# Windowed group-norm attention on eight cores: statistics summed in two parts, weights scaled in the order of the products, fill and projection split moved

## The chip, the cores and the metric

The kernel runs on the 8 cores of one Trainium2 chip. Each core has a tensor engine (PE), a vector engine (DVE), a scalar engine (ACT), GpSimd (POOL) and a queue engine (SP) that issues the transfers. The time is that of the slowest core, in device microseconds (us). No core waits for another.

## The reference

```python
x = x + _L0_conv_ref(_gn(x), w_qkv, w_proj, b_proj)       # x: (4, 32, 98, 384)

def _gn(v, G=32, eps=1e-05):                              # 32 groups of 12 channels
    g = v.reshape(B_, H_, W_, G, C_ // G)
    m = jnp.mean(g, axis=(1, 2, 4), keepdims=True)
    s = jnp.var(g, axis=(1, 2, 4), keepdims=True)
    return ((g - m) / jnp.sqrt(s + eps)).reshape(v.shape)

# _L0_conv_ref: 12 heads of 32; causal over T = 32, for each of the 98 positions
qkv = (x @ w_qkv.T).reshape(B, T, N, 3, H, hd)
attn = jnp.einsum('bhnqd,bhnkd->bhnqk', q, k) * scale     # then masked, then softmax
out = jnp.einsum('bhnqk,bhnkd->bhnqd', attn, v)
return out @ w_proj.T + b_proj
```

## The kernel before, in words

Two cores share a batch. Each loads all of its batch for the statistics, and computes 49 of the 98 positions, 1568 tokens. Channels lie on the 128 partitions in KC = 3 chunks, so a group of 12 channels is four partitions.

**Loading and statistics.** SP brings x in 12 pieces (L267): four blocks of the core's own tokens (3 x 384 and 416 columns in each chunk), then eight pieces of the other half, 1024 down to 336 columns wide. The weights of k, q, v and of the projection follow (L270). DVE takes a record (bn_stats, L533) of every part of a piece, 22 parts in all, and aggregates the 22 records at the end (`mv`, L537). Four small operations make three `moments` of a partition (L567 to L571), PE sums them over a group with the matrix `member` (L294), and DVE makes `var` and `mean` (L575 to L578). POOL raises var to -1/2 (`rstd`, L651). While this goes on PE runs matmuls without a use (`keep_awake`, L370): one after each of four pieces (`AWAKE`), and two behind the group sum.

**Exact products.** Every fp32 operand is split into a high part in fp32r and a low rest. A product is three passes: high x with high w, low x with high w, high x with low w (`PASSES`). ACT makes the high part of x for each block (L443) and POOL the low part (L649). The normalisation is folded into the weights: ACT writes `w_hi` = rstd * w (L449), DVE the rest `w_lo` (L525), in the steps of the table `W_STEPS`. The mean goes through the products too, as two extra columns (`BIAS_N`) in front of the first block; DVE splits it (L544, L546). What stands in those columns of a product is the bias, which DVE takes out (`keep_bias`, L515 and L517) for ACT to use. Behind the last block lie 96 fill columns of the mean (`FILL_N`), which the product of the last v tile reads.

**Products and slots.** The prologue on PE is `PROLOGUE`: three products of k and three of q for block 0, and the last tile of v. A product writes one of four accumulator banks (`ACCS`), so it waits for the keep of the product four places before (`kept`). ACT's `keep` copies a product out of its bank: for k twice, with the bias (`k_pair`, L420), for q once (L416), for v once (L411). Then come 15 slots: slot t attends tile t - 2 (L361), scores tile t (L343) and runs two or three products (`FILLS`). From scores to attention a tile passes DVE (mask and peak, L476, L478), POOL (`shift`, L612), ACT (exponential, L428), DVE (sum and inverse, L483 to L487), POOL (`normalise_p`, L619), DVE (`turn_p`, L495). ACT and DVE split the attended tile (L436, L502) for the projection products "y", the first of which stands in slot 9. The projection's own weights are split once: high part on ACT (L451) ahead of its first keep, low part on POOL (L653).

Each engine runs its instructions in the order in which they are written; semaphores join them.

## Time and profile before

| | us |
|---|---|
| median of 3 runs (lowest, highest) | 130.91 (130.83, 131.32) |
| the profiled execution | 131.79 |
| its span on the slowest core (core 5) | 130.0 |
| spans of the eight cores | 127.1 to 130.0 |
| PE, DVE, POOL, ACT busy on core 5 | 107.6, 75.3, 58.7, 52.2 |

The span goes from a core's first to its last instruction; the time of the execution is a little longer. PE's busy time counts matmuls whose ends are modelled. In the views, a row gives start and length in us, the engine, the line, the operation, what is written and read, and how many instructions it stands for; in brackets is how long the engine had been idle and what ended that. "PEld" is PE's loading of weights. "PEclk" is the granted clock as a share of full speed, 1.00 for 2.4 GHz and 0.50 for 1.2 GHz.

### The profile page before, as it was taken

The page shows a single profiled execution, that of the slowest core. Times are in us where ns is not written, and L with a number is a line of the kernel's source. Part 1 is how long each engine was busy: PE and PEld are TensorE (multiplying, and loading weights), DVE is VectorE, ACT ScalarE, POOL GpSimd, SP SyncE. Part 2 cuts the span into 40 slices and gives each one's busy share as a digit, 9 for nine tenths or more (in the row PEclk, how much of TensorE's full clock was granted, in tenths as well). Part 3 has the DMA queues.
Part 4 walks back from the last instruction along what each step waited for, and adds up shares of the span by engine and source line. Part 5 has one row for each costly group of instructions (what it writes and reads, how often), then busy time and mean ns, then how long its engine had stood idle before and what let it go on. Part 6 is the DMA issues. An engine that isn't in the chain of part 4 may idle for free.

```text
span 130.0 us, 3863 instructions; the slowest of 8 cores (127.1 to 130.0 us)
## 1 busy us (share of the span) xinstructions
PE 107.6 (83%) x1645; PEld 96.5 (74%) x1645; DVE 75.3 (58%) x166; ACT 52.2 (40%) x96; POOL 58.7 (45%) x59
## 2 busy tenths in 40 slices
PE   0010096999499999999999999999999999999990
PEld 0010042698398898989899999999999999897990
DVE  1086897689503355837465464646367768877242
ACT  4064300597555817435563436664431413121000
POOL 6069920106200297637373737272727364671000
PEclk9999999999959999999999999999999999999999
DMA  3999999900000000000000000000000022004053
GB/s 79 233 291 303 313 320 325 326 20 0 0 0 5 15 0 5 3 5 0 5 5 0 5 0 5 0 8 0 5 0 5 0 92 95 8 0 187 17 230 131
DMA packets 3377, 9.88 MB, mean 76 GB/s; under 512 B 512, under 2 KB 1440, under 8 KB 3360
## 3 DMA queue, kind: packets, MB, share of 16 engines
q1 hardware_dynamic: 3360, 9.64, 23.1%
q8 instruction: 13, 0.21, 0.6%
q14 instruction: 4, 0.03, 0.1%
HBM read 7.18 MB, written 2.41 MB: 74 GB/s over the span
## 4 chain that ended last, share of the span: by engine, by line
PE 69%; DMA 10%; DVE 8%; SPq 5%; ACT 4%; issue 2%; POOL 0%; DVEq 0%; ACTq 0%
PE acc L330 25%; PE acc L325 18%; PE acc L327 14%; DMA x_all<-in_x 10%; PE o_bank L361 7%; PE s_bank L343 6%; SPq L267 5%; ACT w_hi L449 3%; DVE x_lo L546 2%; DVE w_lo L525 1%; DVE raw L533 1%; DVE pT_pair L495 1%; DVE mv L537 1%; ACT k_pair L420 1%; DVE x_all L508 1%
## 5 line engine op out<-in xcount | busy, mean ns | idle before, releaser
L612 POOL TENSOR_TENSOR probs<-probs,peak 128x384 f32<-128x384 f32 (+1 forms) x13 | 10.8, 832 | 29.4 <-DVE peak L478 29.4
L619 POOL TENSOR_TENSOR p_pair<-probs,inv_pair 128x768 f32<-128x768 f32 (+1 forms) x13 | 19.3, 1482 | 8.3 <-DVE inv_pair L487 5.9
L476 DVE TENSOR_TENSOR probs<-s_bank,mask 128x384 f32<-128x384 f32 (+1 forms) x13 | 7.2, 556 | 22.6 <-PE s_bank L343 22.6
L330 PE MATMUL acc<-x_hi,w_hi 128*128 128x384 f32 (+2 forms) x72 | 17.8, 356 | 2.2 <-ACT k_pair L420 1.8
L420 ACT ACTIVATE k_pair<-acc,k_bias,parity 128x384 f32<-128x384 f32 (+1 forms) x24 | 14.8, 675 | 7.2 <-PE acc L330 4.7
L330 PE MATMUL acc<-x_hi,w_lo 128*128 128x384 f32 (+2 forms) x72 | 17.3, 350 | 0.0
L330 PE MATMUL acc<-x_lo,w_hi 128*128 128x384 f32 (+2 forms) x72 | 17.2, 348 | 0.0
L533 DVE BATCH_NORM_STATS2 raw<-x_all 128x6 f32<-128x384 f32 (+5 forms) x22 | 11.9, 595 | 7.2 <-DMA x_all<-in_x 7.2
L330 PEld LDWEIGHTS acc<-x_hi,w_hi 128*128 128x128 f32 x72 | 13.2, 193 | 3.7 <-ACT k_pair L420 2.6
L625 POOL TENSOR_TENSOR x_all<-x_all,v_bias 128x384 f32<-128x384 f32 (+1 forms) x13 | 13.2, 1015 | 3.0 <-ACT x_all L411 3.0
L411 ACT COPY x_all<-acc 128x384 f32<-128x384 f32 (+1 forms) x13 | 6.2, 480 | 20.4 <-PE acc L325 20.4
L330 PEld LDWEIGHTS acc<-x_lo,w_hi 128*128 128x128 f32 x72 | 13.6, 195 | 0.1
L330 PEld LDWEIGHTS acc<-x_hi,w_lo 128*128 128x128 f32 x72 | 13.6, 194 | 0.0
L370 PE MATMUL acc<-p_pair 128*128 128x384 f32 x12 | 7.0, 747 | 7.3 <-DVE raw L533 7.3
L495 DVE STREAM_TRANSPOSE pT_pair<-p_pair 128x768 f32<-128x768 f32 (+1 forms) x13 | 12.6, 968 | 0.5 <-POOL p_pair L619 0.5
L649 POOL TENSOR_TENSOR x_lo<-x_all,x_hi 128x1152 fp32r<-128x1152 f32 (+1 forms) x4 | 9.5, 2402 | 4.0 <-ACT x_hi L443 4.0
L508 DVE SCALAR_TENSOR_TENSOR x_all<-acc,b_in,x_all 128x384 f32<-128x384 f32 (+1 forms) x12 | 7.4, 618 | 6.4 <-PE acc L327 6.4
L436 ACT CAST oT_hi<-o_bank 128x384 fp32r<-128x384 f32 (+1 forms) x13 | 6.0, 461 | 12.6 <-PE o_bank L361 12.3
L483 DVE TENSOR_REDUCE total<-probs 128x12 f32<-128x384 f32 (+1 forms) x13 | 7.2, 552 | 5.9 <-ACT probs L428 5.9
L325 PE MATMUL acc<-w_hi,x_hi 128*128 128x384 f32 x39 | 10.4, 375 | 0.0
L370 PEld LDWEIGHTS acc<-p_pair 128*128 128x128 f32 x12 | 3.1, 280 | 9.6 <-DVE raw L533 8.8
L361 PEld LDWEIGHTS o_bank<-pT_pair,x_all 64*32 64x32 f32 (+1 forms) x600 | 7.2, 105 | 3.9 <-issue 3.3
(60 smaller groups left out, 176.3 us busy)
## 6 DMA issues: line engine op xcount, KB each, us to landing
w_raw<-in_w SPq DMA_DIRECT2D x4, 576.0 KB, 14.7
x_all<-in_x SPq DMA_DIRECT2D x3, 576.0 KB, 7.3
out<-x_all SPq DMA_DIRECT2D x3, 576.0 KB, 2.8
x_all<-in_x SPq DMA_DIRECT2D x2, 512.0 KB, 11.8
x_all<-in_x SPq DMA_DIRECT2D x1, 624.0 KB, 10.6
out<-x_all SPq DMA_DIRECT2D x3, 208.0 KB, 1.9
x_all<-in_x SPq DMA_DIRECT2D x2, 256.0 KB, 12.2
x_all<-in_x SPq DMA_DIRECT2D x1, 240.0 KB, 12.5
```

The source lines that it names most:

```text
L325: mm = pe.matmul(dst, xs[xi][:, k, at:at + P], ws[wi][:, 2, k, :], **flags)
L327: mm = pe.matmul(dst, ws[wi][:, 3, k, e * P:(e + 1) * P], oT[i % OTS][xi][:, k, 0:n], **flags)
L330: mm = pe.matmul(dst, ws[wi][:, KINDS.index(kind), k, e * P:(e + 1) * P], xs[xi][:, k, last - n:last], **flags)
L361: mm = pe.matmul(o_bank[HD * h:HD * h + HD, r, c * HALF:c * HALF + wide], v_of(t)[at, head * HD:(head + 1) * HD], pT_pair[t % 2][at, head, ...
L370: pe.matmul(acc[0][:, 0:C], idle[:, 0:P], idle[:, :], start=True, stop=True)
L420: a = act.activation(k_pair[i % 2][:, e, 0:BLOCK_N[i] // T, slot, :], src.rearrange("p (n k) -> p n k", k=T), ACT.Identity, bias=k_bias[:, ...
L495: dve.transpose(pT_pair[t % 2][0:n].rearrange("p h s t -> p (h s t)"), p_pair[t % 2][0:n].rearrange("p h s k -> p (h s k)")).then_inc(p_re ...
L533: dve.bn_stats(raw[:, STATS_AT[i] + n, :], x_all[:, at:at + wide // parts]).then_inc(raw_done, 1)
L612: pool.tensor_tensor(p, p, peak[0:n, t % 2, :].unsqueeze(2).to_broadcast([n, H, T]), ALU.subtract).then_inc(shifted, 1)
L619: pool.tensor_tensor(p_pair[t % 2][0:n], probs[t % 2][0:n].unsqueeze(2).to_broadcast([n, H, PAIR, T]), inv_pair[0:n, t % 2].unsqueeze(3).t ...
L625: pool.tensor_tensor(v_of(t)[0:n, :], v_of(t)[0:n, :], v_bias[0:n, :], ALU.subtract).then_inc(v_biased, 1)
L649: pool.tensor_tensor(xs[1][:, :, at], piece(x_all, b), xs[0][:, :, at], ALU.subtract).then_inc(x_split, 1)
```

## The change

- The statistics are aggregated in two parts: the first 19 records behind piece 8, the last 3 at the end. PE sums both over the groups into one bank, each with its own copy of `member`, scaled by the part's share (`shares`, made by POOL at the start). EPS is added in the first part.
- `AWAKE` covers six pieces instead of four, and two keep-awake matmuls of 128 columns stand between the two group sums, behind the last record.
- `W_STEPS` goes by product, all chunks at a time: eight steps instead of twelve. On DVE, `keep_bias` of the first two products stands between them.
- The fill columns are split by POOL behind `rstd`, and only the last v tile waits for them.
- The projection's high part moves on ACT from ahead of the prologue's keeps to the end of slot 1, its low part on POOL from behind `rstd` to the end of slot 2.

```diff
-AWAKE = range(PIECES - 7, PIECES - 3)
-W_STEPS = [("k", k, 0, P) for k in range(KC)] + [("k", k, P, C - P) for k in range(KC)]
-W_STEPS += [(kind, k, 0, C) for kind in "qv" for k in range(KC)]
+AWAKE = range(PIECES - 7, PIECES - 1)
+EARLY = STATS_AT[-4]
+EARLY_SHARE = PIECE_AT[-4] / PIECE_AT[-1]
+W_STEPS = [("k", slice(0, 1), slice(0, P)), ("k", slice(1, KC), slice(0, P))]
+W_STEPS += [(kind, slice(0, KC), slice(e * P, (e + 1) * P)) for kind in "kq" for e in range(KC) if (kind, e) != ("k", 0)]
+W_STEPS += [("v", slice(0, KC), slice(0, C))]
...
-    return next(n + 1 for n, (w_kind, w_k, first, wide) in enumerate(W_STEPS)
-                if (w_kind, w_k) == (kind, k) and first <= column < first + wide)
+    return next(n + 1 for n, (w_kind, chunks, at) in enumerate(W_STEPS)
+                if w_kind == kind and chunks.start <= k < chunks.stop and at.start <= column < at.stop)
...
                     pe.wait_ge(x_split, (TILE[i][0] if kind == "v" else i) + 1)
-                    pe.wait_ge(mean_split, 1 if kind in "kq" else 2)
+                    pe.wait_ge(mean_split, 1)
+                if unit == ("v", LAST, 0):
+                    pe.wait_ge(fill_split, 1)
                 for s, (xi, wi) in enumerate(PASSES):
                     for k in range(KC):
                         if kind in "qkv":
@@ -364,21 +377,26 @@
                                            start=True, stop=True, tile_position=(HALF * r, HD * h))
                 mm.then_inc(attended, 1)
-            def keep_awake(steps):
+            def keep_awake(steps, wide=C):
                 for _ in range(steps):
-                    pe.matmul(acc[0][:, 0:C], idle[:, 0:P], idle[:, :], start=True, stop=True)
+                    pe.matmul(acc[0][:, 0:wide], idle[:, 0:P], idle[:, 0:wide], start=True, stop=True)
             pe.wait_ge(member_ready, 3)
             pe.wait_ge(idle_cleared, 1)
             pe.wait_ge(first_mean, 1)
-            over_groups(ref_ps, first_mv[:, 0:1]).then_inc(ref_summed, 1)
+            over_groups(ref_ps, member, first_mv[:, 0:1], start=True, stop=True).then_inc(ref_summed, 1)
             for i in AWAKE:
                 pe.wait_ge(raw_done, STATS_AT[i])
                 keep_awake(1)
+            pe.wait_ge(shares_ready, 2)
             pe.wait_ge(moments_ready, 1)
-            over_groups(group_ps, moments[:, :]).then_inc(group_summed, 1)
+            over_groups(group_ps, shares[0], moments[0][:, :], start=True, stop=False)
+            pe.wait_ge(raw_done, STATS_AT[-1])
+            keep_awake(2, P)
+            pe.wait_ge(moments_ready, 2)
+            over_groups(group_ps, shares[1], moments[1][:, :], start=False, stop=True).then_inc(group_summed, 1)
             keep_awake(2)
             for unit in PROLOGUE:
                 product(unit)
...
                 act.copy(xs[0][:, :, own_tokens(b)], piece(x_all, b)).then_inc(x_hi, 1)
             act.wait_ge(rstd_ready, 1)
-            for kind, k, first, wide in W_STEPS:
-                n, at = KINDS.index(kind), slice(first, first + wide)
+            for kind, k, at in W_STEPS:
+                n = KINDS.index(kind)
                 act.wait_ge(w_loaded[kind], 16)
                 act.activation(ws[0][:, n, k, at], w_raw[:, n, k, at], ACT.Copy, scale=rstd[:, :]).then_inc(w_hi, 1)
-            act.wait_ge(w_loaded["p"], 16)
-            act.copy(ws[0][:, 3, :, :], w_raw[:, 3, :, :]).then_inc(wp_hi, 1)
             for unit in PROLOGUE:
                 keep(unit)
             for t in range(SLOTS):
...
                 for unit in units[1:]:
                     keep(unit)
+                if t == 1:
+                    act.wait_ge(w_loaded["p"], 16)
+                    act.copy(ws[0][:, 3, :, :], w_raw[:, 3, :, :]).then_inc(wp_hi, 1)
         @block.vector
...
@@ -533,16 +553,28 @@
                     dve.bn_stats(raw[:, STATS_AT[i] + n, :], x_all[:, at:at + wide // parts]).then_inc(raw_done, 1)
             def aggregate(dst, parts, done):
-                dve.wait_ge(raw_done, parts)
-                dve.bn_aggr(dst[:, :], raw[:, 0:parts, :].rearrange("p i e -> p (i e)")).then_inc(done, 1)
-            def split_mean(at, step):
-                hi, lo = (e[:, :, at] for e in xs)
-                wide = mean[:, :].unsqueeze(2).to_broadcast([P, KC, at.stop - at.start])
-                dve.wait_ge(group_step, step)
+                dve.wait_ge(raw_done, parts.stop)
+                dve.bn_aggr(dst[:, :], raw[:, parts, :].rearrange("p i e -> p (i e)")).then_inc(done, 1)
+            def take_moments(i, parts, eps):
+                mv, to = mvs[i], moments[i]
+                aggregate(mv, parts, aggregated)
+                dve.wait_ge(aggregated, i + 1)
+                dve.tensor_tensor(to[:, 0:1], mv[:, 0:1], ref[:, :], ALU.subtract).then_inc(moments_step, 1)
+                dve.tensor_tensor(to[:, 1:2], ref[:, :], mv[:, 0:1], ALU.subtract).then_inc(moments_step, 1)
+                if eps:
+                    dve.tensor_scalar(mv[:, 1:2], mv[:, 1:2], eps, None, ALU.add).then_inc(moments_step, 1)
+                dve.wait_ge(moments_step, 3 if i == 0 else 5)
+                dve.scalar_tensor_tensor(to[:, 2:3], to[:, 0:1], to[:, 0:1], mv[:, 1:2], ALU.mult, ALU.add).then_inc(moments_ready, 1)
+            def split_mean():
+                hi, lo = (e[:, :, 0:BIAS_N] for e in xs)
+                wide = mean[:, :].unsqueeze(2).to_broadcast([P, KC, BIAS_N])
+                dve.wait_ge(group_step, 2)
...
@@ -556,34 +588,29 @@
                 dve.wait_ge(x_loaded[i], 16)
                 local_stats(i)
                 if i == 0:
-                    aggregate(first_mv, STATS[0], first_mean)
+                    aggregate(first_mv, slice(0, STATS[0]), first_mean)
                 if i == NB:
                     dve.wait_ge(ref_summed, 1)
                     dve.tensor_copy(ref[:, :], ref_ps).then_inc(ref_kept, 1)
-            dve.wait_ge(ref_kept, 1)
-            aggregate(mv, STATS_AT[-1], aggregated)
-            dve.wait_ge(aggregated, 1)
-            dve.tensor_tensor(moments[:, 0:1], mv[:, 0:1], ref[:, :], ALU.subtract).then_inc(moments_step, 1)
-            dve.tensor_tensor(moments[:, 1:2], ref[:, :], mv[:, 0:1], ALU.subtract).then_inc(moments_step, 1)
-            dve.tensor_scalar(var[:, :], mv[:, 1:2], EPS, None, ALU.add).then_inc(moments_step, 1)
-            dve.wait_ge(moments_step, 3)
-            dve.scalar_tensor_tensor(moments[:, 2:3], moments[:, 0:1], moments[:, 0:1], var[:, :],
-                                     ALU.mult, ALU.add).then_inc(moments_ready, 1)
+                if STATS_AT[i + 1] == EARLY:
+                    dve.wait_ge(ref_kept, 1)
+                    take_moments(0, slice(0, EARLY), EPS / EARLY_SHARE)
+            take_moments(1, slice(EARLY, STATS_AT[-1]), None)
             dve.wait_ge(group_summed, 1)
             dve.tensor_copy(group[:, :], group_ps).then_inc(group_step, 1)
             dve.wait_ge(group_step, 1)
             dve.scalar_tensor_tensor(var[:, :], group[:, 0:1], group[:, 1:2], group[:, 2:3], ALU.mult, ALU.add).then_inc(var_ready, 1)
             dve.tensor_tensor(mean[:, :], group[:, 0:1], ref[:, :], ALU.add).then_inc(group_step, 1)
-            split_mean(slice(0, BIAS_N), 2)
+            split_mean()
             dve.wait_ge(rstd_ready, 1)
-            split_w_lo(range(3 * KC))
+            split_w_lo(range(4))
             dve.wait_ge(parity_ready, QUADS * PAIR)
             keep_bias(PROLOGUE[0])
-            split_w_lo(range(3 * KC, len(W_STEPS)))
-            split_mean(slice(BIAS_N + OWN_TOKENS, BIAS_N + OWN_TOKENS + FILL_N), 3)
-            for unit in PROLOGUE[1:2 * KC]:
+            split_w_lo(range(4, 6))
+            keep_bias(PROLOGUE[1])
+            split_w_lo(range(6, len(W_STEPS)))
+            for unit in PROLOGUE[2:2 * KC]:
                 keep_bias(unit)
...
+            pool.wait_ge(member_ready, 3)
+            for i, share in enumerate((EARLY_SHARE, 1 - EARLY_SHARE)):
+                pool.tensor_scalar(shares[i][:, :, :], member[:, :, :], share, None, ALU.mult).then_inc(shares_ready, 1)
...
                 pool.tensor_tensor(xs[1][:, :, at], piece(x_all, b), xs[0][:, :, at], ALU.subtract).then_inc(x_split, 1)
             pool.wait_ge(var_ready, 1)
             pool.tensor_tensor(rstd[:, :], var[:, :], minus_half[:, :], ALU.pow).then_inc(rstd_ready, 1)
-            pool.wait_ge(wp_hi, 1)
-            pool.tensor_tensor(ws[1][:, 3, :, :], w_raw[:, 3, :, :], ws[0][:, 3, :, :], ALU.subtract).then_inc(wp_split, 1)
+            fills = [e[:, :, BIAS_N + OWN_TOKENS:BIAS_N + OWN_TOKENS + FILL_N] for e in xs]
+            means = mean[:, :].unsqueeze(2).to_broadcast([P, KC, FILL_N])
+            pool.wait_ge(group_step, 2)
+            pool.tensor_copy(fills[0], means).then_inc(fill_hi, 1)
+            pool.wait_ge(fill_hi, 1)
+            pool.tensor_tensor(fills[1], means, fills[0], ALU.subtract).then_inc(fill_split, 1)
             for t in range(TILES):
                 shift(t)
...
                     pool.wait_ge(v_bias_spread, 16)
                     bias_v(LAST)
+                if t == 2:
+                    pool.wait_ge(wp_hi, 1)
+                    pool.tensor_tensor(ws[1][:, 3, :, :], w_raw[:, 3, :, :], ws[0][:, 3, :, :], ALU.subtract).then_inc(wp_split, 1)
```

DVE, from the last pieces to the group sum, before (`raw` are the records, `mv` mean and variance of a partition):

```order
L533 BN_STATS raw<-x_all 128x6 [waits x_loaded8]
L533 BN_STATS raw<-x_all 128x6 [waits x_loaded9]
L533 BN_STATS raw<-x_all 128x6 [waits x_loaded10]
L533 BN_STATS raw<-x_all 128x6 [waits x_loaded11]
L537 BN_AGGR mv<-raw 128x2 [waits raw_done,ref_kept]
L567 TENSOR_TENSOR moments<-mv,ref 128x1 [waits aggregated]
L568 TENSOR_TENSOR moments<-ref,mv 128x1
L569 TENSOR_SCALAR var<-mv 128x1
L571 SCALAR_TENSOR_TENSOR moments<-moments,var 128x1 [waits moments_step]
```

and in the change:

```order
L553 BN_STATS raw<-x_all 128x6 [waits x_loaded8]
L557 BN_AGGR mv<-raw 128x2 [waits raw_done,ref_kept]
L564 TENSOR_TENSOR moments<-mv,ref 128x1 [waits aggregated]
L565 TENSOR_TENSOR moments<-ref,mv 128x1
L567 TENSOR_SCALAR mv<-mv 128x1
L569 SCALAR_TENSOR_TENSOR moments<-moments,mv 128x1 [waits moments_step]
L553 BN_STATS raw<-x_all 128x6 [waits x_loaded9]
L553 BN_STATS raw<-x_all 128x6 [waits x_loaded10]
L553 BN_STATS raw<-x_all 128x6 [waits x_loaded11]
L557 BN_AGGR mv<-raw 128x2 [waits raw_done]
L564 TENSOR_TENSOR moments<-mv,ref 128x1 [waits aggregated]
L565 TENSOR_TENSOR moments<-ref,mv 128x1
```

An aggregate and its small operations now stand ahead of the last three pieces as well as behind them.

PE from the first group sum to the prologue, in the change (`share` are the scaled matrices, `p_pair` stands for the cleared tile that keep-awake reads). Before, four rows of 128x384 stood ahead of the one sum of `moments`:

```order
L304 MATMUL o_bank<-first_mv,member 128x1 [waits first_mean,idle_cleared,member_ready]
L383 MATMUL acc<-p_pair 128x384 [waits raw_done] x6
L304 MATMUL o_bank<-moments,share 128x3 [waits moments_ready,shares_ready]
L383 MATMUL acc<-p_pair 128x128 [waits raw_done]
L383 MATMUL acc<-p_pair 128x128
L304 MATMUL o_bank<-moments,share 128x3 [waits moments_ready]
L383 MATMUL acc<-p_pair 128x384 x2
```

DVE in the prologue, before:

```order
L525 SCALAR_TENSOR_TENSOR w_lo<-w_raw,rstd,w_hi 128x384 [waits w_hi,w_loaded_q] x3
L517 TENSOR_SCALAR k_bias<-parity,acc 128x2 [waits acc_done,parity_ready]
L525 SCALAR_TENSOR_TENSOR w_lo<-w_raw,rstd,w_hi 128x384 [waits w_hi,w_loaded_v] x3
L544 CAST x_hi<-mean 128x3x96 [waits group_step]
L546 TENSOR_TENSOR x_lo<-mean,x_hi 128x3x96 [waits group_step]
L517 TENSOR_SCALAR k_bias<-parity,acc 128x2 [waits acc_done] x2
L515 TENSOR_SCALAR bias<-acc 128x1 [waits acc_done] x3
```

and in the change:

```order
L545 SCALAR_TENSOR_TENSOR w_lo<-w_raw,rstd,w_hi 128x3x128 [waits w_hi,w_loaded_k] x2
L537 TENSOR_SCALAR k_bias<-parity,acc 128x2 [waits acc_done,parity_ready]
L545 SCALAR_TENSOR_TENSOR w_lo<-w_raw,rstd,w_hi 128x3x128 [waits w_hi,w_loaded_q] x2
L537 TENSOR_SCALAR k_bias<-parity,acc 128x2 [waits acc_done]
L545 SCALAR_TENSOR_TENSOR w_lo<-w_raw,rstd,w_hi 128x3x128 [waits w_hi,w_loaded_q]
L545 SCALAR_TENSOR_TENSOR w_lo<-w_raw,rstd,w_hi 128x1152 [waits w_hi,w_loaded_v]
L537 TENSOR_SCALAR k_bias<-parity,acc 128x2 [waits acc_done]
L535 TENSOR_SCALAR bias<-acc 128x1 [waits acc_done] x3
```

The second k_bias stands ahead of the last q and of v, and the fill is gone from this engine.

## Rows read from the trace of the kernel before

**Rows 1.** The page, busy us, share of the span, instructions of each engine:

```profile
PE 107.6 (83%) x1645; PEld 96.5 (74%) x1645; DVE 75.3 (58%) x166; ACT 52.2 (40%) x96; POOL 58.7 (45%) x59
```

**Rows 2.** The cores: span and mean granted clock:

```profile
core 5: 130.0 us, clock 0.987
...
core 7: 128.7 us, clock 1.000
```

**Rows 3.** The chain of waits, cores 5 and 7: start, length, engine, written, line:

```profile
40.26 0.66 PE s_bank L343 x45
...
39.01 0.66 PE s_bank L343 x45
```

**Rows 4.** The timeline of core 5, prologue:

```profile
24.16 5.23 ACT L449 ACTIVATE w_hi<-w_raw,rstd 128x128 fp32r<-128x128 f32 x12 [10.18 <-POOL rstd L651]
...
24.70 0.93 PE L330 MATMUL acc<-x_hi,w_hi 128*128 128x386 f32 x3 [0.28 <-ACT w_hi L449]
...
26.53 0.69 PE L330 MATMUL acc<-x_hi,w_hi 128*128 128x386 f32 x3
...
28.12 0.69 PE L330 MATMUL acc<-x_hi,w_hi 128*128 128x386 f32 x3
...
30.34 1.22 ACT L420 ACTIVATE k_pair<-acc,k_bias,parity 128x384 f32<-128x384 f32 x2
30.51 2.94 POOL L653 TENSOR_TENSOR w_lo<-w_raw,w_hi 128x1152 fp32r<-128x1152 f32 x1 [6.39 <-ACT w_hi L451]
...
31.07 2.70 DVE L546 TENSOR_TENSOR x_lo<-mean,x_hi 128x288 fp32r<-128x288 f32 x1
...
31.61 0.47 PEld L330 LDWEIGHTS acc<-x_hi,w_hi 128*128 128x128 f32 x3 [0.45 <-ACT k_pair L420]
...
34.01 2.37 ACT L420 ACTIVATE k_pair<-acc,k_bias,parity 128x384 f32<-128x384 f32 x4 [2.45 <-DVE k_bias L517]
...
35.30 1.27 PE L330 MATMUL acc<-x_hi,w_hi 128*128 128x386 f32 x3 [1.83 <-ACT k_pair L420]
```

**Rows 5.** Windows of cores 5 and 2: busy us, PEclk, DMA share, GB/s:

```profile
36.00:37.00 1.00, 1.00 (x4) 1.00 (x4) 0.00 (x0) 1.00 (x3) 0.00 (x0) 0.50 0.00 0
...
23.00:24.00 1.00, 1.00 (x2) 0.65 (x3) 0.80 (x5) 0.00 (x0) 0.50 (x1) 0.50 0.93 327
```

**Rows 6.** Groups by form, core 5: busy us, mean ns, idle before:

```profile
L612 POOL TENSOR_TENSOR probs<-probs,peak 128x384 f32<-128x384 f32 x12 | 10.0, 833 | 28.9 <-DVE peak L478 28.9
...
L525 DVE SCALAR_TENSOR_TENSOR w_lo<-w_raw,rstd,w_hi 128x384 fp32r<-128x384 f32 x6 | 3.3, 613 | 0.4 <-ACT w_hi L449 0.4
L449 ACT ACTIVATE w_hi<-w_raw,rstd 128x384 fp32r<-128x384 f32 x6 | 3.1, 601 | 0.0
...
L451 ACT CAST w_hi<-w_raw 128x1152 fp32r<-128x1152 f32 x1 | 1.1, 1138 | 0.0
```

**Rows 7.** The timeline of core 7, PE, first product:

```profile
25.00 0.94 PE L330 MATMUL acc<-x_hi,w_hi 128*128 128x386 f32 x3 [0.28 <-ACT w_hi L449]
```

**Rows 8.** Core 5, slots 3 and 5: timeline of POOL, then the chain:

```profile
58.69 0.83 POOL L612 TENSOR_TENSOR probs<-probs,peak 128x384 f32<-128x384 f32 x1 [2.24 <-DVE peak L478]
...
68.44 0.65 PE o_bank L361 x45
```

**Rows 9.** The timeline of core 5, DVE, statistics:

```profile
7.82 0.23 DVE L537 BATCH_NORM_AGGREGATE first_mv<-raw 128x2 f32<-128x18 f32 x1
...
20.12 1.03 DVE L533 BATCH_NORM_STATS2 raw<-x_all 128x6 f32<-128x384 f32 x2 [0.34 <-DMA x_all<-in_x]
21.26 0.75 DVE L537 BATCH_NORM_AGGREGATE mv<-raw 128x2 f32<-128x132 f32 x1
```

**Rows 10.** The timeline of core 5, PE, keep-awake and group sum:

```profile
16.08 5.49 PE L370 MATMUL acc<-p_pair 128*128 128x384 f32 x8 [7.33 <-DVE raw L533]
22.65 0.38 PE L294 MATMUL o_bank<-moments,member 128*128 128x3 f32 x2 [1.08 <-DVE moments L571]
22.89 1.54 PE L370 MATMUL acc<-p_pair 128*128 128x384 f32 x4
```

18 lines of the change are left out of this document (11 added, 7 removed).

## The prediction, made before the changed kernel was run

> **What bounds the kernel now.** I read the page first, then the cores, then the chain of waits, then the timelines of the engines up to 46 us and at two later slots. PE is busy for 107.6 us, 83% of the span, DVE for 58% and POOL for 45% [rows 1]: nothing is to be had from the totals of DVE and POOL, only from holes of PE. The cores say what "slowest" means [rows 2]: core 5 spans 130.0 us with a mean granted clock of 0.987, core 7 spans 128.7 at 1.000. The reader should look for the first scores in each chain: at 40.26 us on core 5 and 39.01 on core 7 [rows 3]. 130.0 - 40.26 = 89.74 and 128.7 - 39.01 = 89.69: behind the first scores both cores take 89.7 us, and what differs lies ahead of them. So I predict the start of the first scores and add 89.7.
>
> Around the span lie 131.79 - 130.0 = 1.79 us in the profiled execution. The median of the runs, 130.91, is 0.88 below the profiled 131.79.
>
> **The hole in the prologue.** The prologue is seven products on PE: three of k, three of q, and the fill tile of v. On core 5 the second begins at 26.53 and the third at 28.12 [rows 4], so a product takes 1.59 us at full rate. The fifth waits 0.45 us for a k_pair (31.61). The sixth starts at 35.30 after 1.83 us of empty PE. The rows ahead of it say why: ACT's keep at 34.01 had waited 2.45 us for k_bias, and k_bias of the second product stands on DVE behind all low halves of the weights and behind the low half of the fill, which took 2.70 us (31.07 to 33.77). POOL's low half of the projection weights ran from 30.51 to 33.45, and DVE's op ended 0.32 us behind it: for most of its 2.70 us it stood still. After the hole the granted clock is 0.50 [rows 5], the lower level of 1.2 GHz, and the last two products take 40.26 - 35.30 = 4.96 us where two at 1.59 take 3.2.
>
> Here a rule is worth weighing. "SBUF — State Buffer", section "Who interferes with whom", in the Trainium skill says that a VectorE instruction with two SBUF inputs and a GpSimd instruction that reads SBUF exclude each other for a whole instruction. The trace agrees, with 2.70 us for an op of 288 columns.
>
> **1. Weights in product order.** On ACT twelve scalings become eight, and the 1.14 us cast leaves the prologue. w_hi begins at 24.16 [rows 4]. Five scalings of 384 columns at 0.60, two narrower ones at 0.4 and 0.5, and one of 1152 priced like the cast at 1.14 [rows 6] make 5.0 us; successive ones overlap by 0.1 (twelve took 5.23), so they end near 28.6. Before, ACT's keeps could not begin until 30.34. On DVE k_bias of the first product follows four low halves (0.4, 0.5 and twice 0.61, from about 25 on), that of the second two more, and the fill (2.70 and its cast) is gone. Then come the last of q and the whole of v, at most three times 0.61. So k_bias of the third is kept near 31.1. ACT's three keeps of k, 1.22 us each [rows 4], then end at 29.8, 31.0 and 32.3; PE wants them at the start of products five, six and seven, at 31.3, 32.9 and 34.5. All are in time. The last q is kept 0.8 us ahead of the scores. All seven products then run without a hole: 24.70 + 1.83 (the first, which still waits for w_hi) + 6 x 1.59 = 36.07, and with 0.1 to the scores 36.17. Against 40.26 that is -4.1 us on core 5, some 1.7 of it the half clock that goes with the hole. On core 7, whose first product starts at 25.00 [rows 7], the same sum gives 36.47 against 39.01: -2.5 us.
>
> **2. The fill on POOL.** It is one cast and one subtract of 288 columns behind the power op. No row shows them; a 384-column subtract takes 0.83 us there [rows 6], so the pair takes 0.6 to 1.7 us from 24.2 on. Nothing waits for the fill before the seventh product. But DVE's first low halves, with two SBUF inputs, want to run from 24.7. Held until 25.6, the first would end at 25.9 and the next, of two chunks, at 26.4, where PE wants them at 26.0 and 26.2. I take +0.2 us, between 0 (they do not meet) and +0.5. By the rule above it is the upper part of that, without it nothing.
>
> **3. The projection split.** ACT's cast now stands ahead of the split of attention 0 and puts it off by at most 1.14 us; PE reads its low half one slot later. The low half on POOL (at most 2.94) falls into the 2.24 us in which POOL sat idle ahead of the shift at 58.69 [rows 8] and puts that off by at most 0.7. The shift feeds the attention that PE begins at 68.44 [rows 8], 9.7 us on. DVE's ops in those slots read PSUM and one SBUF operand. Both cost nothing; without POOL's idle time the price would be up to 2.9 us in one slot.
>
> **4. Statistics ahead.** The last aggregate goes from 22 parts (0.76 us) to 3, and one of 3 took 0.23 [rows 9]; with the added constant gone (0.07) the tail is 0.60 shorter. But the early half stands on DVE ahead of three pieces. Between 0.23 at 3 parts and 0.76 at 22, one of 19 takes 0.67, and with the four small ops, as in the tail of before (21.15 to 22.65 with PE's start), it is near 1.36 us. DVE had been idle only 0.34 us from there to the end [rows 9]. So the last part ends 1.0 us later, and the moments 0.4 later.
>
> PE is later still. It now has six long keep-awake matmuls ahead of the group sum, not four, and two short ones. The four long ones took 16.08 to 21.57 (eight records, 0.64 us apart); the two behind the sum took 1.54 us for four records, 0.385 each [rows 10]. The granted clock reads 1.00 in both stretches, yet the one pitch is nearly twice the other, so until about 21 us the array still ran slow. The fifth and sixth at the fast pitch end at 21.36 + 2 x 0.77 = 22.9; then 0.24 for the early sum and four short records at 0.15 to 0.24: the group sum starts near 23.75, where it started at 22.65. That is **+1.1 us** on core 5. On core 7 everything from the group sum on was 0.3 later [rows 7] while the first pieces that start these matmuls come as early, so I take +0.7. The floor is +0.4 (PE never late), the ceiling +2.0 (fifth and sixth still slow).
>
> **Sum.** Core 5: 40.26 - 4.1 + 0.2 + 1.1 = 37.5, span 127.2. Core 7: 39.01 - 2.5 + 0.2 + 0.7 = 37.4, span 127.1. With 1.79 around it the profiled execution would be at 129.0. The median stood 0.88 lower; part of that is likely a core that lost no clock, which has nothing to get back. I take 0.3 of it: **128.7 us**, 1.7% below 130.91.
>
> **Rivals.** (a) PE's keep-awake queue stays hidden and the moments come last: 0.6 us less, 128.1, or 127.5 with the full 0.88. For it: the pace of PE rose somewhere near 21 us, and short records may be shorter than I think. 20%.
> (b) No gain: the hole stays. k_bias of the third product now stands behind the wait for the second product and behind all of v. If it came past 33 us, product seven would wait as before, and the clock would fall with it. That needs 2 us more on DVE than my sum and gives 130.4 to 131. 7%.
> (c) Slower: PE's array runs slow through the six long matmuls and into the products. Core 2 shows it, with a granted clock of 0.50 at 23 to 24 us [rows 5], when PE had waited for the group sum. Before, that was hidden, as the products waited for biases later on; now they are the path. The long ones cost 0.9 over my sum and each slow product 1.3 to 1.6. From two slow products on it is 128.7 + 0.9 + 2.6 = 132.2. Against it: the change leaves PE hardly idle from 16 us to the products. 5%. "TensorE: Matmul & The Clock Gate", section "What's actually happening", in the Trainium skill has the array at the lower rate by default and after idling; core 2's 0.50 agrees.
> My forecast has the other 68%, with a spread of its own from 127.9 to 129.6.
>
> **Numbers.** About 0.5%, 0.65 us, is what a measurement of this kernel can tell from no change. Faster than 130.26: my case and (a), 0.88. Same: (b), 0.07. Slower: (c), 0.05. The range takes in the bounds of the two unknown prices and (a): 127.3 to 130.1.
>
> **What would show it.** Right: first scores at 37 to 37.5 us on the late cores; no wait for k_pair over 0.3 us in the prologue; a granted clock of 1.00 from 24 to 40 us; the last part of the statistics 0.8 to 1.0 us later than before, and the group sum behind PE's own short matmuls, not behind the moments; no PE gap next to POOL's projection split. Wrong: a PE hole past 30 us, a clock of 0.50 in the first products, or a new PE gap at the attentions of slots 3 to 5.

## The result, and the profile after

The changed kernel takes **129.25 us** (median of 4 runs, 128.99 to 129.64), beside 130.87 for the kernel before (4 runs, 130.74 to 131.32): ratio 0.9873, 95% interval 0.9833 to 0.9912. Forecast were 128.7 us, 127.3 to 130.1. The profiled execution took 129.64, with a span of 127.8 on core 5. Medians and ratios here and below count the executions in which no die stood at a lower clock and which lie within 1.5% of the kernel's fastest (two of six for e6, five of ten for e5, all but one for e1, e3 and e12).

The cores (span, mean granted clock) answer to [rows 2]:

```profile
core 0: 126.0 us, clock 1.000
core 1: 125.1 us, clock 1.000
...
core 5: 127.8 us, clock 0.999
core 6: 126.1 us, clock 1.000
core 7: 127.4 us, clock 1.000
```

The chain of waits of cores 5 and 7, as [rows 3]:

```profile
36.93 0.66 PE s_bank L356 x45
...
36.47 0.66 PE s_bank L356 x45
```

The first scores come 3.33 us earlier on core 5 and 2.54 on core 7. But 127.8 - 36.93 = 90.87 and 127.4 - 36.47 = 90.93: behind them both take 1.1 to 1.2 us more than the 89.7 of before. So there are two things to find: what the prologue gave, and who took 1.2 us behind it.

The timeline of core 5 in the prologue, as [rows 4, 9, 10]:

```profile
15.62 7.31 PE L383 MATMUL acc<-p_pair 128*128 128x384 f32 x12 [6.76 <-DVE raw L553]
...
19.23 0.67 DVE L557 BATCH_NORM_AGGREGATE mv<-raw 128x2 f32<-128x114 f32 x1
...
20.40 1.47 DVE L553 BATCH_NORM_STATS2 raw<-x_all 128x6 f32<-128x432 f32 x3
...
21.91 0.24 DVE L557 BATCH_NORM_AGGREGATE mv<-raw 128x2 f32<-128x18 f32 x1
...
22.44 0.22 DVE L569 SCALAR_TENSOR_TENSOR moments<-moments,mv 128x1 f32<-128x1 f32 x1
...
22.77 0.28 PE L304 MATMUL o_bank<-moments,share 128*128 128x3 f32 x2
...
22.91 0.69 PE L383 MATMUL acc<-p_pair 128*128 128x128 f32 x4
...
23.43 0.28 PE L304 MATMUL o_bank<-moments,share 128*128 128x3 f32 x2
...
24.78 0.42 POOL L686 CAST x_hi<-mean 128x288 fp32r<-128x288 f32 x1
24.85 4.48 ACT L467 ACTIVATE w_hi<-w_raw,rstd 128x128 fp32r<-128x128 f32 x8 [10.88 <-POOL rstd L682]
25.28 0.67 POOL L688 TENSOR_TENSOR x_lo<-mean,x_hi 128x288 fp32r<-128x288 f32 x1
...
25.39 2.17 DVE L545 SCALAR_TENSOR_TENSOR w_lo<-w_raw,rstd,w_hi 128x128 fp32r<-128x128 f32 x4 [0.73 <-ACT w_hi L467]
25.40 0.92 PE L343 MATMUL acc<-x_hi,w_hi 128*128 128x386 f32 x3 [0.29 <-ACT w_hi L467]
...
29.24 3.45 ACT L438 ACTIVATE k_pair<-acc,k_bias,parity 128x384 f32<-128x384 f32 x6
```

The reader should see four things. PE waits for nothing after 25.40: the hole ahead of the sixth product is gone. The second moments are complete at 22.66, yet the group sum starts at 23.43: PE's own queue holds it, twelve records of long matmuls until 22.93 and the short ones behind. POOL's subtract of the fill and DVE's first low half, both with two SBUF inputs, show as busy together from 25.39 to 25.95 (what that hides is told with the fill below), and PE waits for neither. ACT is done with w_hi at 29.33 and goes straight to the keeps.

And the 1.2 us: PE on core 5 in slot 2 (the last column in brackets is the idle time before and what the profile names for it):

```profile
48.35 0.68 PE L338 MATMUL acc<-w_hi,x_lo 128*128 128x384 f32 x3
48.87 0.69 PE L338 MATMUL acc<-w_lo,x_hi 128*128 128x384 f32 x3
50.40 0.77 PE L343 MATMUL acc<-x_hi,w_hi 128*128 128x384 f32 x3 [0.84 <-ACT x_all L429]
```

Between the product of v tile 1 (L338) and the next product of q (L343) PE stands still for 0.84 us. Cores 3, 4, 6 and 7 have the same hole (0.85, 0.77, 0.31, 0.86); cores 0, 1 and 2 don't, and take 89.8 us behind the first scores.

### The profile page after: what moved, and what is told of

The parts are those of the page before. It is cut to its first block, busy times and chain, and to the rows that moved or that the text cites. A ratio compares the mean times of both kernels' runs of the same rounds, so it can differ in the third digit from the quotient of the medians.

```text
span 127.8 us, 3878 instructions; the slowest of 8 cores (125.1 to 127.8 us)
## 1 busy us (share of the span) xinstructions
PE 108.1 (85%) x1655; PEld 96.8 (76%) x1655; DVE 73.0 (57%) x164; ACT 51.4 (40%) x92; POOL 60.5 (47%) x63
## 4 chain that ended last, share of the span: by engine, by line
PE 82%; DMA 8%; DVE 4%; issue 1%; ACT 1%; SPq 1%; POOL 0%
PE acc L343 31%; PE acc L338 18%; PE acc L340 14%; DMA x_all<-in_x 8%; PE o_bank L374 7%; PE acc L383 6%; PE s_bank L356 6%; DVE raw L553 2%; SPq L277 1%; DVE pT_pair L515 1%; DVE x_all L528 1%; POOL rstd L682 0%; ACT oT_hi L454 0%; ACT x_all L429 0%; ACT w_hi L467 0%
## 5 line engine op out<-in xcount | busy, mean ns | idle before, releaser
L639 POOL TENSOR_TENSOR probs<-probs,peak 128x384 f32<-128x384 f32 (+1 forms) x13 | 10.8, 832 | 32.2 <-DVE peak L498 32.2
L343 PE MATMUL acc<-x_hi,w_hi 128*128 128x384 f32 (+2 forms) x72 | 17.2, 346 | 1.1 <-ACT x_all L429 0.8
L343 PE MATMUL acc<-x_hi,w_lo 128*128 128x384 f32 (+2 forms) x72 | 16.9, 342 | 0.0
L343 PE MATMUL acc<-x_lo,w_hi 128*128 128x384 f32 (+2 forms) x72 | 16.8, 341 | 0.0
L383 PE MATMUL acc<-p_pair 128*128 128x384 f32 (+1 forms) x20 | 9.5, 625 | 6.8 <-DVE raw L553 6.8
L343 PEld LDWEIGHTS acc<-x_hi,w_hi 128*128 128x128 f32 x72 | 12.9, 188 | 2.3 <-ACT x_all L429 1.1
L343 PEld LDWEIGHTS acc<-x_lo,w_hi 128*128 128x128 f32 x72 | 13.2, 189 | 0.1
L343 PEld LDWEIGHTS acc<-x_hi,w_lo 128*128 128x128 f32 x72 | 13.1, 189 | 0.0
L515 DVE STREAM_TRANSPOSE pT_pair<-p_pair 128x768 f32<-128x768 f32 (+1 forms) x13 | 12.6, 968 | 0.5 <-POOL p_pair L646 0.5
L383 PEld LDWEIGHTS acc<-p_pair 128*128 128x128 f32 x20 | 4.6, 259 | 10.4 <-DVE raw L553 8.6
L434 ACT ACTIVATE x_all<-acc,bias 128x384 f32<-128x384 f32 (+1 forms) x12 | 7.1, 588 | 9.0 <-PE acc L343 7.1
## 6 DMA issues: line engine op xcount, KB each, us to landing
x_all<-in_x SPq DMA_DIRECT2D x1, 624.0 KB, 10.6
```

Source lines behind the costliest of these rows:

```text
L343: mm = pe.matmul(dst, ws[wi][:, KINDS.index(kind), k, e * P:(e + 1) * P], xs[xi][:, k, last - n:last], **flags)
L383: pe.matmul(acc[0][:, 0:wide], idle[:, 0:P], idle[:, 0:wide], start=True, stop=True)
L515: dve.transpose(pT_pair[t % 2][0:n].rearrange("p h s t -> p (h s t)"), p_pair[t % 2][0:n].rearrange("p h s k -> p (h s k)")).then_inc(p_re ...
L639: pool.tensor_tensor(p, p, peak[0:n, t % 2, :].unsqueeze(2).to_broadcast([n, H, T]), ALU.subtract).then_inc(shifted, 1)
```

## The experiments

Two explanations of the hole, with the names that the expectations use. **Theory A**: PE waits for ACT's copy of v out of its bank, which the projection's cast (L484) has put off. **Theory C**: PE's instructions are brought in by blocks, and PE gets to the next block before it is there. What speaks for C are small transfers that no instruction of the program issues. The page lists them (queue, packets, MB, share of the DMA engines):

```profile
q8 instruction: 13, 0.21, 0.7%
```

The windows of core 5, then of core 0, show one each (columns as in [rows 5]; 33 GB/s for 0.5 us is 16.5 KB):

```profile
47.00:47.50 0.50, 0.50 (x62) 0.50 (x57) 0.06 (x1) 0.50 (x3) 0.36 (x1) 1.00 0.17 33
...
42.00:42.50 0.50, 0.50 (x5) 0.50 (x4) 0.41 (x1) 0.00 (x0) 0.50 (x1) 1.00 0.13 33
```

On the cores with the hole the transfer begins 10.5 to 11.0 us behind the first scores, on those without at 6.0. In the kernel before seven of eight cores had the late transfer and no hole. Counted in the program (a weight load and a matmul are two instructions, four in float32, a wait is one), that q product begins at PE's instruction 683 before the change and at 704 after it. A third theory, of the clock, concerns what the keep-awake matmuls are for.

### Is it the position in PE's stream?

**e3**, the kernel before with

```diff
             over_groups(ref_ps, first_mv[:, 0:1]).then_inc(ref_summed, 1)
+            for _ in range(5):
+                pe.matmul(acc[1][:, 0:1], idle[:, 0:P], idle[:, 0:1], start=True, stop=True)
```

> The kernel before with five matmuls of one column more on PE at 8.5 us, where PE is idle: 20 PE instructions more, nothing else. Theory C: PE's stream goes on to the unloaded stretch one product earlier, and a hole of 0.3 to 0.9 us opens in slot 2 behind the product of v 1; 0 to 1.2 us, ratio 1.000 to 1.009. It may be smaller than in the change, as the prologue of the kernel before runs 2 to 4 us slower. Theory A: nothing moves, no hole, ratio 1.000.

Measured: ratio to before 1.002 (0.9984 to 1.0056). In the profile the hole stands on cores 4 and 7, with 90.83 and 90.74 us behind the first scores, and exactly these two have the late transfer (at +10.6 and +10.9); the other six take 89.7 to 89.9. This kernel has nothing of the change, and no cast in slot 1. Core 4:

```profile
51.68 0.59 PE L330 MATMUL acc<-x_hi,w_hi 128*128 128x384 f32 x2 [0.58 <-ACT x_all L413]
```

**e4**, the whole change with the projection split back ahead of ACT's first keep and behind POOL's fill:

```diff
-                if t == 1:
-                    act.wait_ge(w_loaded["p"], 16)
-                    act.copy(ws[0][:, 3, :, :], w_raw[:, 3, :, :]).then_inc(wp_hi, 1)
```

> The whole change, but the projection split back in the prologue: the cast on ACT ahead of its keeps, the low half on GpSimd behind the fill. Theory C: the hole in slot 2 stays, 90.9 us behind the first scores on most cores. Theory A: the hole goes, 89.7 us. Apart from that, GpSimd's 2.4 us of low half now meets VectorE's low halves of q and v, each waiting for the other: k_bias of the third product up to 2.4 us later, which PE has 0.9 us of slack for; first scores 0 to 1.5 us later than with the whole change. Ratio 0.985 to 1.000 under C, 0.978 to 0.992 under A.

Measured: 129.56 us, ratio 0.9892 (0.9826 to 0.9958). The hole stays, on cores 0, 2, 3 and 4 (0.50 to 0.59), again those with the late transfer. Theory A falls: the cast is not in slot 1 here. And the split costs next to nothing in the prologue: from the first product to the first scores it is by the timeline 11.51 us on every core, where the change has 11.46. That is not because nothing met. On core 5 POOL's low half and DVE's k_bias of the third product stand like this:

```profile
29.53 3.26 POOL L688 TENSOR_TENSOR w_lo<-w_raw,w_hi 128x1152 fp32r<-128x1152 f32 x1 [4.51 <-ACT w_hi L469]
30.17 2.65 DVE L535 TENSOR_SCALAR k_bias<-parity,acc 128x2 f32<-128x2 f32 x1
```

The k_bias took 2.65 us, where it takes 0.23 in the change, and ended 0.03 us behind POOL. Only k_bias of the third product, which PE needs last, was left to be hit: ACT's k_pair of it was done at 34.15, and PE came to the seventh product at 34.29.

**e5**, the change with the same five small matmuls.

> The changed kernel with five more one-column float32 matmuls in the wait for the last quarters, that is 20 more instructions on TensorE ahead of everything after it; nothing else is different, and the five take under 0.5 us of a wait of several. Theory C (TensorE's instructions come in blocks of 16 KB, and one transfer of a block falls where the stream passes from the v1 product to the q product in slot 2): the pass moves 20 instructions later in the stream and the boundary now falls ahead of the v1 product or in it. The hole of 0.8 us ahead of the q product is gone; either none is left (the time behind the first scores back at 89.7 to 90.0 us on all cores, span about 1.0 below that of the change, 126.8) or it stands one product earlier, ahead of v1, with the same 1.2 us. Theory A (the hole is TensorE waiting for ScalarE's copy of v1): same hole at the same product, 90.9 us behind the first scores.

Measured: ratio to before 0.9975 (0.9932 to 1.0019), so this alone took back most of what the change gave. The ten executions took 129.78 to 133.64 us, the profiled one 131.90, with core 3 alone at 130.1 and its clock at 0.999. On core 3, the only one with the late transfer, the hole did not vanish, it moved one product forward, ahead of v, as the second case of theory C says, and it was larger than the 1.2 us that I expected:

```profile
46.04 0.71 PE L356 MATMUL s_bank<-k_pair,x_all 64*32 64x64 f32 x48
49.42 0.76 PE L338 MATMUL acc<-w_hi,x_hi 128*128 128x384 f32 x3 [2.67 <-issue]
...
56.52 0.79 PE L338 MATMUL acc<-w_hi,x_hi 128*128 128x384 f32 x3 [0.73 <-issue]
```

Its first scores are at 35.90, so PE goes on at +13.5 us. In the change core 5 goes on at 50.40 - 36.93 = +13.5 too, and cores 3, 4 and 7 likewise (core 6 at +12.9). **Where the transfer is the late one, PE can go on some 13 to 13.5 us behind the first scores**, and the hole is as long as PE is early: in the change it is ready at +12.6, in this kernel at +10.8. It now comes again one slot later, since v begins at 704, 958 and 1212 and a slot has 254 instructions: cores 1, 2, 4, 5 and 6 have holes of 0.2 to 0.7 us in later slots.

The places can be counted in the traces too, as PE's weight loads, matmuls and separate waits are recorded in their order (by this count all places are five lower than in the program's). In the change, e3, e4, e7, e8 and e9 PE stands still behind its record 699 on every core that has the hole, whichever product that record belongs to. In e5 core 3 stands still behind records 699, 955, 1211 and 1467, and the other cores behind 1211, 1467 and 1723: 256 apart each time. A wait for another engine would stay with its product; this one stays with the place in PE's stream.

### Which part of the change does what?

**e7**, the kernel before with the statistics in two parts and the longer keep-awake (six long, two of 128 columns) alone:

> The kernel before with the statistics in two parts and the longer keep-awake alone (no product order, fill and projection split where they were). My sum of the prediction: the group sum comes 0.7 to 1.1 us later by TensorE's own matmuls on the cores where these bound it, and the hole between the k products stays, so 0.5 to 1.0 us slower than before unless the clock gives more back: where before had 0.50 for a stretch (cores 5 and 2) it is now 1.00, which returns 0.5 to 1 us there. So between -0.5 and +1.0 us against before. Theory C adds 1.2 us where the transfer falls in slot 2 at the pass to the q product: this kernel's stream has the same count as the change's, so the hole of 0.5 to 0.9 us stands there too on some cores, and the tail there is 90.7 to 91; without theory C the tail is 89.7 on all.

Measured: ratio 1.0033 (1.0003 to 1.0063). The cores are all at 0.997 to 1.000, and the two that in the profile of before came late to the first scores with half the clock (40.0 and 40.2 by the timeline, cores 0 and 5) are at 38.8 and 37.5. But cores 3, 4, 6 and 7 have the hole of slot 2, with 90.6 to 90.7 us behind the first scores. On the slowest core (7, at 129.6) the hole took 0.9 us of what the clock had given.

**e8**, the whole change with the fill on DVE, behind the low halves of v:

> The whole change, with the fill written by VectorE, behind the low halves of the bias and just ahead of where it next has work, instead of by GpSimd. The fill's own price: if the two on VectorE take 0.3 to 0.8 us and have cover (its next user is the v product of the last columns), the first scores stay where they were, 35.3 to 36.9, and the time is within 0.3 us of the change: the move to GpSimd gives nothing. If VectorE is late with the low halves of v, the v product or the one behind it waits by up to 0.8 us, and the time is 0.3 to 0.8 us more. Theory C leaves the hole in slot 2 as it is in the change, since TensorE's stream is the same.

Measured: 129.63 us, ratio 0.9922 (0.9894 to 0.995). From the first product to the first scores it is 11.46 to 11.50 us, as in the change. The two operations on DVE, core 5:

```profile
30.55 0.35 DVE L615 CAST x_hi<-mean 128x288 fp32r<-128x288 f32 x1
30.94 0.46 DVE L617 TENSOR_TENSOR x_lo<-mean,x_hi 128x288 fp32r<-128x288 f32 x1
```

The subtract that took 2.70 us beside POOL's projection split [rows 4] takes 0.46 without it. So the move of the fill gives nothing once the split is away; e4 shows the same of the split once the fill is away. With the product order, one of the two is enough.

What the product order gives by itself no run shows. An estimate from [rows 4]: with 0.46 us for the fill's low half instead of 2.70, everything behind it on DVE comes 2.24 us earlier, and the k_pair that let PE go on at 35.30 is there by 33.1, ahead of PE, which was free at 35.30 - 1.83 = 33.47. So breaking up the meeting of the fill and the split, in the old order of the weights, may close the hole as well. The order with neither of the two moved, and a move without the order, were not run.

**e1**, order, fill and split alone, with statistics and keep-awake (four long) as before:

```diff
-AWAKE = range(PIECES - 7, PIECES - 1)
+AWAKE = range(PIECES - 7, PIECES - 3)
```

> The change without its statistics part: one aggregate, one group sum, keep-awake as before the change; weights in product order, the fill on GpSimd and the projection split in slots 1 and 2 stay. Theory C (code): the new 0.84 us hole of PE in slot 2 comes where PE's instruction stream goes on to a stretch that is not loaded yet, and the 21 more PE instructions of the change moved that place one product forward. Then there is no hole here, the span behind the first scores is 89.7 us again on every core, and since PE's queue no longer puts the group sum off by 0.7 us the first scores come at 35.5 to 36.3 us on the late cores: span 125.2 to 126.2, ratio to the kernel before 0.970 to 0.978 (0.988 for the whole change). Theory A (ACT): PE waits for ACT's copy of v 1, which the moved projection cast put off. Then the hole stays: 1.2 us more, ratio 0.979 to 0.987.

**e2**, the whole change, but four long keep-awake matmuls and no short ones:

> The whole change, but four long keep-awake matmuls and no short ones, as before the change; the statistics stay in two parts. Theory C: 5 PE instructions more than before the change instead of 21, so no hole in slot 2 and 89.7 us behind the first scores. The group sum then waits for the moments, 0.4 to 0.7 us after those of the kernel before; first scores 0.2 to 0.7 us later than with the statistics as before. Ratio 0.973 to 0.982. Theory A: hole stays, ratio 0.982 to 0.99.

Measured: e1 128.90 us, ratio 0.9816 (0.977 to 0.9861); e2 130.29, ratio 0.9906 (0.9871 to 0.9941). Neither has a hole in slot 2 (the q product begins at 683 and 688), and both have lost something else: in every execution one to six of the eight cores stand at a mean clock of 0.97 to 0.99. In e2 the cores 0 and 2 reach the first scores at 38.87 and 38.98. Both kernels so missed the ratios that theory C alone gave them (0.970 to 0.978 and 0.973 to 0.982).

### The version without either loss

**e6** is e1 with two matmuls of 192 columns ahead of the group sum, and **e11** is the change with four long ones and two of 192:

```diff
+            pe.wait_ge(raw_done, STATS_AT[-1])
+            keep_awake(2, 192)
             pe.wait_ge(moments_ready, 1)
             over_groups(group_ps, member, moments[0][:, :], start=True, stop=True).then_inc(group_summed, 1)
```

> The steps of the product order, the fill on GpSimd and the split in the slots, without the statistics in two parts; of the keep-awake matmuls four long ones as before, and then, behind the last quarter and ahead of the group sum, two of 192 columns (8 more instructions). Theory C: the q product of slot 2 begins 13 instructions before its place in the change, so no hole there, 89.7 to 90.0 us behind the first scores on all cores. Theory of the clock: the granted clock fell to 0.50 at 22.5 us on three cores of the kernel that had the order alone, because TensorE had stood idle 1.2 to 2.3 us ahead of the group sum; two matmuls in that gap keep it up on all cores: clock 1.00, first scores at 35.3 to 36.5 on all, span 125 to 126.2, time 127.6 to 128.4, about 1.0 us less than the change. Against it (the clock falls for other reasons): at least one core at 0.50 for some us again, span 127, time 128.9.

Measured: ratio 0.9813 (0.978 to 0.9846), 128.13 us in the profiled execution, from two executions only; so four kernels were set side by side on one chip (e9 is the change itself, e10 is e6, e12 is e1):

> The changed kernel itself, again, on the chip of the three others, so that they stand side by side. 129.2 to 129.7 us, ratio to before 0.987 to 0.990; some cores have the hole ahead of the q product of slot 2, ending at 13.2 to 13.5 us behind the first scores.

> The kernel with order, fill and split of the change and two matmuls of 192 columns ahead of the group sum, again. Theory C with the theory of the clock: no hole, no dip of the clock, 128.1 to 128.6 us, 1.0 to 1.2 us less than the change on the same chip. If the first time of this kernel was luck of the two undisturbed runs that it had, it comes out within 0.4 us of the change.

> The changed kernel with four long keep-awake matmuls instead of six, and two of 192 columns instead of 128: 8 instructions fewer on TensorE. Theory C says more than that the hole goes: the block is there at about 13.3 us behind the first scores where its transfer is the late one, and the boundary is now four matmuls (0.7 us) into the q product of slot 2, reached at about 13.1: on cores with the late transfer the q product starts without a wait and loses 0 to 0.4 us inside, so the time behind the first scores is 89.8 to 90.3 instead of 90.9. TensorE's own queue ahead of the group sum is 1.5 us shorter, so the sum follows the moments, 0.3 to 1.0 us earlier on the cores that it bound: first scores 35.3 to 36.5, span up to 126.6, time 128.2 to 128.8. If the clock falls on a core (it did with four long ones and none ahead of the sum): 129 to 130.5.

> Order, fill and split of the change with the statistics and keep-awake of before, again. It lost the clock on three of eight cores in its first profile; if that is how it is, its median lies 0.3 to 0.8 us above the kernel with the two matmuls of 192 columns (128.6 to 129.2), with cores at a granted clock of 0.98 to 0.99 in nearly every execution. If not, the two are equal within 0.2 us.

| kernel | median us | ratio to before (95%) | moments | first scores | cores with the hole |
|---|---|---|---|---|---|
| e9, the change | 128.92 | 0.9829 (0.9788 to 0.987) | 22.37 | 36.26 | 2 |
| e11, change, 4 long + 2 of 192 | 128.52 | 0.9791 (0.9743 to 0.9839) | 22.35 | 35.96 | 0 |
| e10, e1 + 2 of 192 | 128.24 | 0.9761 (0.9726 to 0.9796) | 22.01 | 35.60 | 0 |
| e12, order, fill, split | 129.12 | 0.9861 (0.9807 to 0.9916) | 22.09 | 36.47 | 0 |

(Moments and first scores: mean over the eight cores of the profiled execution, by the timelines.) All six times of e10 (127.86 to 128.55) lie under all six of the change (128.71 to 129.91); the gain of 0.68 us is less than the 1.0 to 1.2 expected.

PE on core 7 of e12, which had its moments at 22.61, by the timeline:

```profile
15.87 4.49 PE L383 MATMUL acc<-p_pair 128*128 128x384 f32 x8 [7.71 <-DVE raw L548]
22.66 0.59 PE L304 MATMUL o_bank<-moments,member 128*128 128x3 f32 x2 [2.30 <-DVE moments L564]
23.11 2.91 PE L383 MATMUL acc<-p_pair 128*128 128x384 f32 x4
25.24 1.74 PE L343 MATMUL acc<-x_hi,w_hi 128*128 128x386 f32 x3
```

and its windows:

```profile
23.00:26.00 3.00, 3.00 (x7) 1.79 (x7) 1.89 (x8) 1.62 (x4) 1.61 (x3) 0.50 0.93 346
26.00:29.00 3.00, 3.00 (x11) 3.00 (x10) 1.07 (x3) 2.86 (x5) 0.00 (x0) 0.50 0.05 16
```

The same for core 3 of e10, whose moments were there at 22.63:

```profile
16.25 4.36 PE L383 MATMUL acc<-p_pair 128*128 128x384 f32 x8 [8.12 <-DVE raw L550]
21.24 0.92 PE L383 MATMUL acc<-p_pair 128*128 128x192 f32 x4 [0.63 <-DVE raw L550]
22.68 0.38 PE L304 MATMUL o_bank<-moments,member 128*128 128x3 f32 x2 [0.53 <-DVE moments L566]
22.93 1.54 PE L383 MATMUL acc<-p_pair 128*128 128x384 f32 x4
24.74 0.93 PE L343 MATMUL acc<-x_hi,w_hi 128*128 128x386 f32 x3 [0.28 <-ACT w_hi L464]
```

```profile
23.00:26.00 3.00, 2.72 (x11) 1.72 (x11) 2.07 (x8) 1.80 (x5) 1.61 (x3) 1.00 0.94 334
```

The first stood idle 2.30 us ahead of the sum, its granted clock was then 0.50 (1.2 GHz) until 29 us, four records of keep-awake took 2.91 us instead of 1.54, and its first scores came at 38.67. The second had two matmuls in that gap, kept 1.00 (2.4 GHz), and had them at 36.28. On twelve more cores of before, e1, e2, e3 and e12 the clock falls to 0.50 between 21.6 and 23.1 us, and on all of them PE had stood idle 1.7 to 2.4 us ahead of the sum. Not every core with a gap falls: core 0 of e12 waited 1.21 us and read 1.00 after it. No core of e6, e9, e10 or e11 fell in the profiled executions.

e11's expectation of up to 0.4 us lost inside the q product (it begins at 696, eight instructions ahead of the boundary) is hardly tested: one core had the late transfer, and took 89.91 us behind the first scores.

## Why the prediction was right, and where it was not

**The hole, -4.1 us on core 5, -2.5 on core 7: right.** From first product to first scores by the chain it was 40.26 - 24.70 = 15.56 and is 36.93 - 25.40 = 11.53, so -4.03; core 7: 14.01 to 11.54, -2.47. All eight cores now take the same 11.46 to 11.48 us by the timeline, and 1.83 for the first product came out to the hundredth. e1, e10 and e12 show it without the rest of the change, on the cores that kept their clock (11.46 to 11.50; the others took 11.9 to 13.35). Which of the three moves closes the hole is shown only as far as e4 and e8 go.

**The fill, +0.2: the rule held, and it cost PE nothing.** POOL's pair took 1.09 us, inside my 0.6 to 1.7. The rule of the Trainium skill ("SBUF — State Buffer", "Who interferes with whom") has POOL's subtract and a low half exclude each other. The trace agrees. The first low half of core 5 in the change, and below it the same operation in e8, where POOL has no work beside it:

```profile
25.39 0.71 DVE L545 SCALAR_TENSOR_TENSOR w_lo<-w_raw,rstd,w_hi 128x128 fp32r<-128x128 f32 x1 [0.73 <-ACT w_hi L467]
...
24.83 0.35 DVE L545 SCALAR_TENSOR_TENSOR w_lo<-w_raw,rstd,w_hi 128x128 fp32r<-128x128 f32 x1 [0.73 <-ACT w_hi L467]
```

It took twice as long and ended at 26.10, 0.15 us behind the subtract: it was held, and counts as busy while held. The row of all four low halves hides that, with 2.17 us against 2.03 in e8. PE's third pass, which reads them, began at 26.69, so no wait followed. What I had too large was the stretch of the meeting: I had it end 1.44 us behind the start of w_hi (25.6 against 24.16), and it ended 1.10 behind (25.95 against 24.85).

**The projection split, nothing: right, its reason not tested.** On POOL (core 5, timeline) the low half ends ahead of the shift, which still waits for DVE's peak:

```profile
53.09 2.65 POOL L701 TENSOR_TENSOR w_lo<-w_raw,w_hi 128x1152 fp32r<-128x1152 f32 x1
56.46 0.83 POOL L639 TENSOR_TENSOR probs<-probs,peak 128x384 f32<-128x384 f32 x1 [0.73 <-DVE peak L498]
```

I had counted on DVE's operations there reading only one operand from SBUF. None ran on core 5 between 51.56 and 55.83, so nothing was met; and the k_bias of e4, which reads PSUM and one SBUF operand, was held for 2.4 us by the same subtract.

**Statistics, moments +0.4: right in the mean.** e10 and e11 differ in this alone ahead of the sum. The last piece's statistics end at 20.57 us (mean of the cores) in e10 and 21.56 in e11, +1.0 as forecast; from there to the moments it takes 1.44 and 0.80, -0.64 for the 0.60 forecast; so the moments come 0.34 later. Aggregating ahead costs more than it saves here: DVE had next to no idle time to put it in. On cores 5 and 7 of the two profiled executions the last part ends 0.72 and 0.58 later and the moments come 0.07 later and 0.08 earlier. A single core says little here, as the last part ends at 19.8 on one core and at 21.4 on another in the kernel before.

**Group sum, +1.1 on core 5, +0.7 on core 7: right in kind, too large.** PE's queue holds the sum on cores 0, 2, 3 and 5, by 0.2 to 0.9 us; on 1, 4, 6 and 7 the moments are last, which was rival (a). The group sum came 0.78 later on core 5 and 0.08 earlier on core 7, the first product 0.70 later on core 5 and 0.07 earlier on core 7. The twelve long records ended at 22.93, as I had it (22.9), with an earlier start and a slower pace; the group sum followed them by 0.50 us, where I had allowed 0.85. And on core 7 I had put PE's queue last at all: there it was the moments.

**The tail, 89.7 us: wrong, and the step that failed.** "behind the first scores both cores take 89.7 us ... So I predict the start of the first scores and add 89.7." I held that constant because the slots' work was the same. It was, but its place in PE's stream of instructions was not: the statistics part adds 21 instructions. That is worth +1.13 us on core 5. All in all, 20 of 48 profiled cores in the six kernels whose q product begins at 703 or 704 (the change twice, e3, e4, e7, e8) had the late transfer, and all 20 the hole; of the 28 others none. In the seven kernels where it begins at 683 to 696 (before, e1, e2, e6, e10, e11, e12) 39 cores had the late transfer and not one the hole (in e10 two of them lose 0.1 and 0.2 us inside the q product, at the same record 699). On core 5 I had said 127.2: 0.57 too much ahead of the scores, most of it the group sum and the fill, and 1.17 too little behind them. That the first miss paid for half of the second, and kept the total 0.6 us off, is luck. With 89.8 behind them core 5 would have spanned 126.7 instead of 127.8; in e9, where another core was last, the hole cost 127.1 - 126.8 = 0.3.

The Trainium skill ("Runtime: NRT & Kernel Launch", "Instruction fetch mechanics") tells of refills in blocks of 16 KiB, 256 instructions, whose crossing is mostly hidden. The 16.5 KB agree, and so do the 256 records between the stops of e5. Most crossings are hidden here too; this one was not, at 0.2 to 1.1 us idle, and in e5 at 2.67. Why the transfer comes at +5.5 to +6.3 on one core and at +10.5 to +11.3 on another is not settled. That PE waits for the block is what all runs fit; the trace holds no record of that wait, and on some cores it names ACT's copy instead.

**Rivals.** (a), the moments last, held on four cores of eight. (b), the hole stays, did not happen. (c), slow clock, did not happen in the change, but its mechanism is real: e1, e2 and e12 have it, and the six long and two short matmuls are what keeps it out. It is the one thing in the statistics part that pays.

**The offset to the median.** I took 0.3 us off the profiled sum; the median lay 0.39 under the profiled execution.

## What to carry to other kernels

A change that adds or removes a few instructions on a long unrolled engine moves all that follows against the blocks in which code arrives; a few of no account, counted, can cost or give about 1 us (1.1 on the last core of the change, the ratio from 0.9873 to 0.9975 in e5), so look for the small instruction transfers, count the records up to the stop, and compare "time behind a fixed event" on every core before believing a gain or a loss. When a wait is shortened by splitting work ahead, price the split on the engine that does it: here 1.44 us became 0.80, and the extra operations took 1.0. And keep the array busy through the last gap ahead of the critical products with as little as covers it: two narrow matmuls did what two long and two short ones did, and did not hold the sum up.
